# Token-major stages in three tiles of 128 tokens, with residual and bias sums as TensorE products

## The diff under test

A group's 384 tokens are held as three tiles of 128 tokens instead of four of 96; a tile then crosses the boundary of two sequences. The embeddings are transposed as they are gathered, and VectorE scales them and adds the transposed positions while it copies xT out of PSUM, which ScalarE did before. The residual in front of the first norm comes from a product of xT with the identity, and bo from a product of ones with three bfloat16 parts of the bias, both summed in PSUM with the product by Wo; the output bias of the attention layer is added by such a product too, in place of a float32 one. The third norm (hn), whose input lies in SBUF, copies its scale to PSUM first and reads it from there. GpSimd's addition of bo and VectorE's of the residual are gone. Slots, the units that are GpSimd's (still eleven), and several waits between engines are placed anew.

```diff
+NT = GT // D
+
+PIECES = ((0, 0, 96, 0, 0), (0, 96, 128, 0, 1), (1, 0, 64, 32, 1), (1, 64, 128, 0, 2), (2, 0, 32, 64, 2),
+          (2, 32, 128, 0, 3))
 R = N // 4
 RING = 8
 UT = 4 * GT
-POOL_UNITS = (2, 3, 5, 9, 11, 13, 17, 18, 20, 22, 23)
+POOL_UNITS = (0, 2, 3, 5, 8, 13, 14, 18, 20, 22, 23)
...
-PE_AT = {"xT": -21,
-         "qk": -18,
-         "v": -13,
+PE_AT = {"xT": -18,
+         "qk": -13,
+         "v": -11,
          "p1T": 27,
-         "aT": 28,
+         "aT": 29,
          "wo": 32,
          "n1T": 36,
          "f1": (37, 39),
          "o": 83,
          "xfT": 87,
          "lg": 89,
-         "rank": 93}
-ACT_AT = {"xT": -19,
-          "qk": -17,
-          "v": -11,
+         "rank": 94}
+ACT_AT = {"qk": -11,
+          "v": -9,
           "exp1": 25,
-          "aT": 30,
+          "aT": 31,
           "x1T": 38,
           "relu": (40, 42),
           "hnT": 56,
           "q2k2": 58,
-          "v2": 61,
+          "v2": 59,
           "exp2": (66, 67, 72, 76),
           "p2T": (70, 72, 75, 77),
-          "aU": 78,
+          "aU": 80,
           "xfT": 90,
-          "row": 91,
-          "gexp": 95,
+          "row": 90,
+          "gexp": 91,
           "pT": 29}
-DVE_AT = {"x0": -21,
+DVE_AT = {"xT": -11,
           "nmax": 27,
-          "rs1": 28,
-          "r1": 36,
+          "rs1": 29,
+          "stats0": 36,
           "n1": 39,
           "r2T": 48,
-          "stats1": 49,
+          "stats1": 48,
           "n2": 53,
           "stats2": 54,
           "hn": 56,
-          "mean": (38, 50, 55, 89),
-          "shift": (67, 69, 74, 76),
+          "mean": (38, 49, 55, 88),
+          "shift": (67, 71, 74, 76),
           "invert": 79,
-          "a2T": 82,
+          "a2T": 86,
           "h2": 87,
           "xf": 91,
           "router": 95,
           "place": 99}
 POOL_AT = {"gather": -23,
-           "bo": -8,
            "p1n": 30,
            "rsqrt0": 41,
-           "rsqrt1": 51,
-           "h": 56,
-           "rsqrt2": 60,
+           "rsqrt1": 52,
+           "h": 55,
+           "rsqrt2": 61,
            "kx": 65,
-           "rsqrt3": 91,
+           "rsqrt3": 90,
...
+        emb_in = sb("emb_in", [D, NT, D])
+        posT = sb("posT", [128, N])
+        xT = [sb(f"xT_{p}", [128, GT]) for p in range(2)]
+        bias_hi = sb("bias_hi", [1, 2, 3, D], BF16)
+        bias_rem = sb("bias_rem", [1, 2, 2, D])
+        bias3 = sb("bias3", [3, 2, D], BF16)
...
+        rstd_ps, posf = QP[:, GT:GT + NT], QP[:, GT + NT:GT + 2 * NT]
...
+            for k in range(2):
+                sp.wait_ge(S["bo_ok"] if k == 0 else S["ob_ok"], 1)
+                sp.dma_start(bias3[:, k, :], bias_hi[:, k, :, :]).then_inc(S["ld_bias"], 16)
+                sp.wait_ge(S["ld_bias"], 16 * (k + 1))
...
-                    for g, gp, gt in due(t, p, r, POOL_AT["bo"]):
-                        if peeled(g) and g == 0:
-                            pool.wait_ge(S["ld_b"], 16)
-                            pool.wait_ge(S["ld_rows"], 16)
-                        pool.wait_ge(S["x0_ok"], g + 1)
-                        if not (peeled(g) and g < 2):
-                            pool.wait_ge(S["r1_ok"], g - 1)
-                        pool.tensor_tensor(x0b[gp][:, :, :], x0[:, :, :],
-                                           Rw("bo").unsqueeze(1).to_broadcast([N, GB, D]), ALU.add)\
-                            .then_inc(S["x0b_ok"], 1)
...
-                        for bb in range(GB):
+                        for i in range(NT):
                             pool.indirect_dma_start(
                                 out=sorted_rows,
-                                out_offset=bass.IndirectOffsetOnAxis(ap=posu[gp][:, bb:bb + 1], axis=0),
-                                in_=row[gp][:, bb, :], in_offset=None).then_inc(scattered[gp], 16)
+                                out_offset=bass.IndirectOffsetOnAxis(ap=posu[gp][:, i:i + 1], axis=0),
+                                in_=row[gp][:, i, :], in_offset=None).then_inc(scattered[gp], 16)
...
-                    for g, gp, gt in due(t, p, r, ACT_AT["xT"]):
-                        act.wait_ge(S["xT_ps"], g + 1)
-                        act.activation(xT[:, :], feat(RA1), ACT.Copy).then_inc(S["xT_ok"], 1)
...
+                        act.activation(vS[gp][:, :, :], tokv(RA1 if peeled(g) and g < 2 else RB1), ACT.Copy).then_inc(S["v_ok"], 1)
...
-                        pe.wait_ge(S["x0_ok"], g + 1)
-                        if not (peeled(g) and g < 3):
-                            pe.wait_ge(S["n2_ok"], g - 2)
-                        for b in range(GB):
-                            ins = pe.transpose(cols(RA1, b), x0[:, b, :], ident[0:N, 0:N])
+                        pe.wait_ge(gathered[gp], 16 * NT * gt + 16 * NT)
+                        if not (peeled(g) and g < 2):
+                            pe.wait_ge(S["aT_ok"], g - 1)
+                        elif g == 1:
+                            pe.wait_ge(S["v_ok"], 1)
+                        for i in range(NT):
+                            ins = pe.transpose(tl(RA1, i), emb_in[:, i, :], ident)
                         ins.then_inc(S["xT_ps"], 1)
                     for g, gp, gt in due(t, p, r, PE_AT["qk"]):
                         pe.wait_ge(S["xT_ok"], g + 1)
+                        if not (peeled(g) and g < 3):
+                            pe.wait_ge(S["k2_ok"], g - 2)
+                            pe.wait_ge(S["v2_ok"], g - 2)
+                        elif g > 0:
+                            pe.wait_ge(S["k_ok"], g)
+                        pe.matmul(feat(S0), A("wq"), xT[gp][:, :], start=True, stop=True).then_inc(S["q_ps"], 1)
+                        pe.matmul(feat(S1), A("wk"), xT[gp][:, :], start=True, stop=True).then_inc(S["k_ps"], 1)
+                    for g, gp, gt in due(t, p, r, PE_AT["v"]):
                         if not (peeled(g) and g < 4):
-                            pe.wait_ge(S["p2_ok"], GB * (g - 3))
-                        pe.matmul(feat(S0), A("wq"), xT[:, :], start=True, stop=True).then_inc(S["q_ps"], 1)
-                        pe.matmul(feat(S1), A("wk"), xT[:, :], start=True, stop=True).then_inc(S["k_ps"], 1)
-                    for g, gp, gt in due(t, p, r, PE_AT["v"]):
-                        if not (peeled(g) and g < 2):
-                            pe.wait_ge(S["aT_ok"], g - 1)
+                            pe.wait_ge(S["aU_ok"], g - 3)
+                        elif g == 2:
+                            pe.wait_ge(S["edge_p"], 8)
+                        elif g == 3:
+                            pe.wait_ge(S["cb_ok"], 1)
+                        vb = tokv(RA1 if peeled(g) and g < 2 else RB1)
                         for b in range(GB):
-                            ins = pe.matmul(tokv(RA1)[:, b, :], cols(xT, b), A("wv"), start=True, stop=True)
+                            ins = pe.matmul(vb[:, b, :], cols(xT[gp], b), A("wv"), start=True, stop=True)
                         ins.then_inc(S["v_ps"], 1)
 
                     for g, gp, gt in due(t, p, r, PE_AT["p1T"]):
                         ins.then_inc(S["p1T_ps"], 1)
                     for g, gp, gt in due(t, p, r, PE_AT["aT"]):
                         pe.wait_ge(S["pT_ok"], g + 1)
-                        if peeled(g) and g + 2 >= G:
+                        if not (peeled(g) and g == 0):
                             pe.wait_ge(S["n2_ok"], g)
-                            pe.wait_ge(S["v_ok"], g + 1)
-                        else:
-                            pe.wait_ge(S["xT_ok"], g + 3)
-                            pe.wait_ge(S["v_ok"], g + 1)
+                        pe.wait_ge(S["v_ok"], min(G, g + 2) if peeled(g) else g + 2)
...
+                        pe.matmul(tile3(RA0), ones_b[0:3, :], bias3[:, 0, :].unsqueeze(1).to_broadcast([3, NT, D]),
+                                  start=True, stop=False)
+                        for i in range(NT):
+                            pe.matmul(tl(RA0, i), tl(xT[gp], i), ident, start=False, stop=False)
+                            ins = pe.matmul(tl(RA0, i), tl(aT, i), Bc("wo"), start=False, stop=(i == NT - 1))
                         ins.then_inc(S["wo_ps"], 1)
                     for g, gp, gt in due(t, p, r, PE_AT["n1T"]):
                         pe.wait_ge(S["n1_ok"], g + 1)
                         if not (peeled(g) and g + 2 >= G):
-                            pe.wait_ge(S["v_ok"], g + 3)
-                        for bb in range(GB):
-                            ins = pe.transpose(cols(RA1, bb), n1[:, bb, :], ident[0:N, 0:N])
+                            pe.wait_ge(S["xT_ok"], g + 3)
+                        for i in range(NT):
+                            ins = pe.transpose(tl(RA1, i), n1[:, i, :], ident)
...
+                        if not (peeled(g) and g == 0):
+                            pe.wait_ge(S["p2_ok"], GB * g)
                         else:
-                            pe.wait_ge(S["p2_ok"], GB * g)
```

(135 more changed lines are left out.)

155 lines of the change are left out of this document (80 added, 75 removed).

## What the kernel has to compute

```python
# 1. token layer: additive attention, a feed-forward part, two layer norms with scale and shift
x = emb[tokens] * sqrt(128) + positional_encoding(96, 128)
q, k, v = x @ Wq + bq, x @ Wk + bk, x @ Wv + bv
scores = einsum('d,bijd->bij', attn_scale, tanh(q[:, :, None, :] + k[:, None, :, :]))
x = layer_norm(x + (softmax(scores) @ v) @ Wo + bo, g1, beta1)
h = layer_norm(x + relu(x @ W1 + bf1) @ W2 + bf2, g2, beta2)

# 2. attention layer of 8 heads, with a column bias from an edge list
n = layernorm(h)                                   # no scale, no shift
q, k, v = heads(n @ q_w.T + q_b), heads(n @ k_w.T + k_b), heads(n @ v_w.T + v_b)
h = h + (softmax(q @ k.T / 4 + col_bias) @ v) @ o_w.T + o_b

# 3. expert layer, the best one of 8 experts for each token
xf = layernorm(h)
e = argmax(xf @ Wr + br)                           # the gate over one expert is 1
out = h + relu(xf @ W1[e] + b1[e]) @ W2[e] + b2[e]
```

## The kernel as it stood

| | |
|---|---|
| median of 3 runs | 1138.53 us (1137.97 to 1143.35) |
| the profiled execution's own time, its span | 1140.65 us, 1138.3 us |
| busy in the span: TensorE, VectorE, ScalarE, GpSimd | 947.1, 881.5, 850.5, 878.9 us |
| TensorE's mean granted clock | 0.925 |
| chain that ended last, by engine | GpSimd 38%, issue 19%, TensorE 18%, VectorE 13%, ScalarE 5% |
| GpSimd units (L488) | 176, 487.7 us, 2788 ns each |
| tanh (L606) | 384, 555.4 us, 1484 ns each |
| indirect gathers of embeddings (L505) | 64, 61.1 us, 955 ns each |

### Its profile

The page is one execution under the profiler, slowest core; times in us unless marked ns, Lnnn a source line. Parts: engine busy times, 40 slices in busy tenths (PEclk is TensorE's granted clock), DMA queues, the critical chain, the costliest instruction groups (busy, mean ns, idle before and its releaser), DMA issues.

```text
span 1138.3 us, 25245 instructions
## 1 busy us (share of the span) xinstructions
PE 947.1 (83%) x8894; PEld 544.8 (48%) x8895; DVE 881.5 (77%) x1760; ACT 850.5 (75%) x1170; POOL 878.9 (77%) x641
## 2 busy tenths in 40 slices
PE   1767698998898898989898989898989877469996
PEld 1123334453545354545454444445444555369995
DVE  3996887989898988888888889888988564435553
ACT  1898698989797979797979898989889433035553
POOL 6887797999999999998999999989988532234443
PEclk9888899999999999998999999989999986579998
DMA  5110000000000000000000000000000500123331
GB/s 157 56 36 7 2 8 1 8 15 8 15 8 15 9 16 9 16 8 15 9 15 8 15 10 15 9 15 9 15 2 15 163 12 19 31 85 92 93 90 34
DMA packets 23269, 33.12 MB, mean 29 GB/s; under 512 B 4992, under 2 KB 16770, under 8 KB 23174
## 3 DMA queue, kind: packets, MB, share of 16 engines
q1 hardware_dynamic: 15766, 17.51, 5.3%
q0 software_dynamic: 7408, 14.23, 4.8%
HBM read 20.09 MB, written 12.16 MB: 28 GB/s over the span
## 4 chain that ended last, share of the span: by engine, by line
POOL 38%; issue 19%; PE 18%; DVE 13%; ACT 5%; DVEq 3%; DMA 2%; POOLq 1%; SPq 0%
POOL ring L488 21%; PE bank L719 5%; POOL sorted_rows L564 3%; POOL emb_in L505 3%; DVE ring L1087 3%; ACT ring L606 3%; POOL rstd L476 3%; POOL kx L536 2%; DVEq L1256 2%; POOL n2g L513 1%; PE bank L801 1%; PE rb_banks L859 1%; DVE ytmp L1264 1%; DVE w1b L1258 1%; POOL x0b L548 1%
## 5 line engine op out<-in xcount | busy, mean ns | idle before, releaser
L606 ACT ACTIVATE ring<-ring 128x1536 f32<-128x1536 f32 x384 | 555.4, 1484 | 10.5 <-DVE ring L1087 9.9
L488 POOL TENSOR_TENSOR ring<-kS,qS 128x1536 f32<-128x1536 f32 x176 | 487.7, 2788 | 10.3 <-PE bank L719 9.9
L719 PE MATMUL bank<-ring,scale_win 128*32 128x384 f32 x3072 | 325.0, 520 | 49.2 <-ACT p L610 31.0
L1087 DVE TENSOR_TENSOR ring<-kS,bank 128x1536 f32<-128x1536 f32 x208 | 360.4, 1738 | 3.3
L719 PEld LDWEIGHTS bank<-ring,scale_win 128*32 128x32 f32 x3072 | 73.0, 111 | 165.8 <-issue 75.6
L689 ACT ACTIVATE hbT<-bank,pack_b_sb 128x128 f32<-128x128 f32 x224 | 64.0, 368 | 75.5 <-PE bank L951 71.6
L580 POOL DMA_INDIRECT out<-yout,rin x56 | 55.3, 987 | 74.8 <-DVE yout L1267 71.9
L564 POOL DMA_INDIRECT sorted_rows<-row,posu x64 | 61.6, 962 | 38.4 <-issue 20.7
L505 POOL DMA_INDIRECT emb_in<-emb,tok_g x64 | 61.1, 955 | 28.6 <-POOL tok_g L502 13.9
L476 POOL TENSOR_TENSOR rstd<-ve,mhalf 96x4 f32<-96x4 f32 x64 | 66.4, 1037 | 5.3
L1157 DVE TENSOR_REDUCE nm<-s_banks 96x8 f32<-96x768 f32 x64 | 59.8, 935 | 7.0 <-PE s_banks L848 7.0
(11 more groups left out here) (204 smaller groups left out, 1604.7 us busy)
## 6 DMA issues: line engine op xcount, KB each, us to landing
rin<-sorted_rows SPq DMA_DIRECT2D x56, 129.0 KB, 2.1
edge_buf<-edge_keys SPq DMA_DIRECT2D x8, 384.0 KB, 3.1
ring<-w1m SPq DMA_DIRECT2D x1, 2048.0 KB, 8.6
ring<-w2m SPq DMA_DIRECT2D x8, 256.0 KB, 6.9
sorted_rows<-padrow POOLq DMA_DIRECT2D x1, 1032.0 KB, 12.5
emb_in<-emb,tok_g POOLq DMA_INDIRECT x64, 3.0
sorted_rows<-row,posu POOLq DMA_INDIRECT x64, 2.5
pack_b_sb<-pack_b SPq DMA_DIRECT2D x1, 969.5 KB, 7.6
```

Of the source, the lines that this page charges most:

```text
L488: pool.tensor_tensor(ring[:, r % RING, :].rearrange("p (c b j) -> p c b j", c=4, b=GB), kS[p][:, :].rearrange("p (b j) -> p b j", b=GB).un ...
L606: act.activation(ring[:, r % RING, :], ring[:, r % RING, :], ACT.Tanh).then_inc(S["tanh_ok"], 1)
L719: ins = pe.matmul(SC[32 * c:32 * c + 32, 0:GT], scale_win[:, 31 - r:63 - r], ring[:, r % RING, c * GT:(c + 1) * GT], start=(r == 0), stop= ...
L1087: dve.tensor_tensor(ring[:, r % RING, :].rearrange("p (c b j) -> p c b j", c=4, b=GB), kS[p][:, :].rearrange("p (b j) -> p b j", b=GB).uns ...
```

## A guess before measuring

GpSimd's own work, together with ScalarE's in-order waits, was taken to pace the window. 52 us from about 12.5 full windows plus some 8 from the first windows and drain made 60 us less: 1078 us, range 1056 to 1106.

## Measured

The kernel now needs 4.3% less time.

| | before | changed |
|---|---|---|
| median of 4 runs | 1139.24 us (1137.97 to 1143.35) | 1091.22 us (1086.03 to 1095.36) |
| ratio | | 0.957, 95% interval 0.952 to 0.962 |
| profiled execution, its span | 1140.65, 1138.3 us | 1086.03, 1084.1 us |
| busy: TensorE, VectorE, ScalarE, GpSimd | 947.1, 881.5, 850.5, 878.9 us | 918.2, 820.8, 840.9, 815.9 us |

The kernel became 48 us faster. The profiled execution of the changed kernel was its fastest, so the two traces differ by 54.2 us. One GpSimd instruction, p1n, runs once per group; its starts mark the windows. From its first to its last start it is 813.8 us before (74.7 to 888.5) and 768.8 after (75.3 to 844.1): 45.0 us less. From the last p1n to the first weight copy of the expert stage it is 117.6 and 107.8 us: another 9.8; the first p1n starts 0.6 us later. The expert stage itself is the last 132.2 us in both.

What follows compares the result with a forecast made beforehand.

Steps and rivals of the forecast that it cites:

- GpSimd's term: GpSimd, per window: a scatter, a gather, the bo addition, a quarter of four powers and two additions go, 5.8 us less.
- a full window: A window carrying all stages: 4.2 us less, to about 51.6; about 12.5 such windows give 52 us.
- The floor: ScalarE, per window: it loses little work, so its 49.4 us becomes the limit on the gain.
- The term for hn: VectorE's third norm, per window: falls from 3.7 us to an estimated 1.4.
- the hoped-for gain behind it: ScalarE's hnT waits 2.65 us a window for the transpose behind the slow hn, counted as helping pace the window.
- The part outside the full windows: The lighter first windows and the drain: some 8 us more gained, the expert stage untouched.
- The case for slower: TensorE's queue: new waits and added products hold score products back 1.5 us a window more than saved, 1158 us; slower 0.07.

## Review

### Why the prediction was right, and where its terms were off

The prediction said 1078 us (1056 to 1106), faster, because GpSimd's work paces the windows. The kernel took 1091.2 us, and the direction and the cause hold.

- **Main cause: less work on GpSimd.** In the kernel before, GpSimd was busy 50.6 of 55 us and waited for no other engine to speak of, and the window was 55.16 us. Leaving out one gather and the bias addition alone, 2.7 us of GpSimd work a window, made it 52.75 us and the kernel 28.5 us faster (1112.6 us). Putting 4.4 us of such work back into the changed kernel (a gather, a scatter, an addition, powers of four columns) made its window 54.86 us and cost 36.3 of the 48 us (1127.5 us), with GpSimd at 50.7 of 55 us again. For the middle windows, which the whole change brought from 55.16 to 52.3 us, this is shown from both sides; how the gain at the start and the end of the kernel divides among the engines is not shown.
- **The size of GpSimd's term was too big.** 5.8 us a window were forecast. By the rows: four scatters of 0.96 became three of 1.02 (0.8 us), the gathers likewise (0.8), the addition of bo went (1.3), four powers (one in each norm) fell from 1.04 to 0.88 (0.6, where 1.0 was forecast as if their time went by columns), two additions fell from 1.28 to 1.00 (0.6): 4.1, and some 0.6 of issue gaps (1.0 forecast). So 4.7.
- **The window fell less than GpSimd's work.** 4.2 us a full window were forecast (55.8 to 51.6); the middle window went from 55.16 to 52.3, by 2.9. The 55.8 was itself too big, counted from units in a stretch. Behind the first three windows, the other twelve gave 34 us in the traces; 52 were forecast for 12.5 full ones.
- **The floor was named wrongly.** ScalarE's work was forecast to stop the gain. Its busy time is 50.7 of 55 us, 48.2 in a window of 52.3 us, so 4 us a window were left. What the traces show in its place is the chain from GpSimd's power through VectorE's hn, units and statistics to GpSimd's next power: GpSimd waits 9.6 us in 350 for these statistics, 1.4 us a window, which it did not before. Taken off the 4.7 us, that leaves 3.3, near the 2.9 measured. With 3.6 us of work without a use put on VectorE these waits and those for the router's maximum more than doubled, from 10.0 to 23.7 us, and the kernel took 1117.6 us, 26.4 more. VectorE's relief is thus needed to keep the gain, although it bought little by itself: with hn freed in the kernel before, VectorE had 2.2 us less to do in 55 and the middle window did not move (55.17 us; 1132.4 us in all).
- **The term for hn was put down to the wrong thing.** The forecast had hn, the third norm on VectorE, fall from 3.7 to 1.4 us because its scale comes from PSUM; it fell to 1.0. But with the scale in SBUF again the changed kernel took 1089.3 us, the same, and hn's tiles 332 ns in the middle: no GpSimd unit stands behind the power there any more, so there is nothing to wait for. In the changed order the PSUM copy is worth nothing that the medians show; the trace has a wait of hn, and 5 us more, in the first windows alone. Nor did the hoped-for gain behind it come: hnT, ScalarE's copy of hn's transpose, still waits 2.5 us a window, after 2.65.
- **The part outside the full windows was forecast at 8 us and is more.** The first three windows gave 10.8 us and the drain (from the last window to the expert stage) 9.8 in the traces, which differ by 54.2 us in all; the medians differ by 48. The 52 of the full windows were too many and the 8 too few, and that the sum of 60 came so near is in part luck. The drain was as long as before (117.9 us) with GpSimd's work put back, where the granted clock over its first 71.5 us was 0.71, against 0.86 in the changed kernel and 0.82 before; how much of it is clock and how much work stays open.
- **The case for slower did not come.** The strongest was that the three residual products, the bias product and new waits delay the score products, for 1158 us. The products were busy 7.6 and 2.0 us over six windows, 1.6 us a window, as forecast (1.5); the Wo products fell from 1.9 to 1.2 us a window. TensorE is busy 50.1 of 55 us at a granted clock of 0.97, 47.6 us a window, where it was 49.4 at the same clock.
- **Not forecast: where the units stand.** The prediction did not weigh the new places of GpSimd's units. With the old places the changed kernel took 1103.1 us, 11.9 more. Of the 15.9 us between the two traces, 11.1 lie in the first three windows, where one conversion of the setting up took 6.17 us on VectorE instead of 0.17 and ended together with two GpSimd units. The ten middle windows took 3.2 us more in all, though GpSimd waits 16 us in 350 for ring buffers there.

### What to carry to other kernels

When every engine looks 88 to 92% busy, find the one that waits for nobody: here its waits in the trace told it, and the evenness of the period (55.16 us, window after window) fitted; the busy share alone does not. Take its own work off first, item by item from the rows, and expect only part of it back, because the next chain (here GpSimd to VectorE and back) is close behind; then look at the slots again, the first windows included, since work that only they have can come to lie badly. Before a workaround for a slow instruction is kept, look at what the other engine does beside it: a reordering may have cured it.

### What was not expected of the hardware

A VectorE instruction with only SBUF operands can take as long as GpSimd's arithmetic beside it. In the changed kernel the gate product, 128x3 elements, takes 2.66 us (0.15 before). VectorE's timeline:

```profile
528.56 0.16 DVE L1242 CAST posu<-bank 128x3 uint32<-128x3 f32 x1
528.63 2.91 DVE L1244 TENSOR_TENSOR row<-gexp,ginv 128x3 f32<-128x3 f32 x1
```

And GpSimd's:

```profile
525.94 5.57 POOL L505 TENSOR_TENSOR ring<-kS,qS 128x1536 f32<-128x1536 f32 x2
```

The product ends at 531.54 us, GpSimd's pair of units at 531.51: it waited to the end of the pair, through all of its second unit. In the kernel before, the conversion ahead of it (posu from posf, SBUF to SBUF) bore such a wait, 1.28 us; it now reads PSUM and takes 0.16, and the wait has moved on to the product. The Trainium skill, "SBUF — State Buffer", section "Who interferes with whom", states that a VectorE instruction with two SBUF inputs contends with a GpSimd instruction that reads SBUF, by a shared port pair that it calls "an exclusive lock". The trace agrees: the product has two SBUF inputs, and it ended within 0.03 us of the units. The wait ran on through a second GpSimd unit that began after the product had started. The profile counts such a wait as busy time of the blocked instruction: some 2.5 of VectorE's 47 busy us in 55 are this one product's waiting. With the units at their old places the product takes 0.43 us.
